# A graph-attention kernel: ring of four split-weight buffers, residual sums by DMA, mean by an opening matmul

**Trace summary.** One profiled execution on the slowest core, in us unless ns is written; L12 is line 12 of the kernel. 1 busy time (PEld: TensorE's weight loads), 2 busy tenths in 40 slices (PEclk: granted clock), 3 DMA queues, 4 the chain that ended last, 5 costly groups with the idle time before them and its releaser, 6 DMA issues.

```text
span 1903.8 us, 38522 instructions
## 1 busy us (share of the span) xinstructions
PE 1818.4 (96%) x13952; PEld 1746.8 (92%) x13952; DVE 1734.2 (91%) x2915; ACT 1249.3 (66%) x2993; POOL 657.0 (35%) x1018
## 2 busy tenths in 40 slices
PE   5899999999999999999999999999999999999997
PEld 3899999989999899998999999999999989999897
DVE  5889989898998989989899998999989899898997
ACT  4657657685666856667576675777657676576754
POOL 1523506244151532506234062441615325162000
PEclk9899999999999999999999999999999999999999
DMA  6642210263112721136211461114601345000101
GB/s 148 74 45 46 24 35 29 40 120 48 37 32 37 138 29 43 37 56 112 23 46 34 64 114 12 48 40 72 110 1 54 49 93 75 18 7 12 45 23 34
DMA packets 58365, 100.12 MB, mean 53 GB/s; under 512 B 3904, under 2 KB 49728, under 8 KB 54080
## 3 DMA queue, kind: packets, MB, share of 16 engines
q0 software_dynamic: 4608, 33.56, 17.9%
q1 hardware_dynamic: 53568, 64.11, 10.7%
HBM read 181.40 MB, written 16.91 MB: 104 GB/s over the span
## 4 chain that ended last, share of the span: by engine, by line
PE 79%; DVE 14%; ACT 3%; issue 3%; DMA 0%; SPq 0%; DVEq 0%; ACTq 0%
PE acc L784 22%; PE acc L786 21%; PE acc L785 21%; PE ps_w L746 11%; DVE g_lo L401 6%; DVE g_full L386 4%; PE ps_h L734 3%; ACT g_hi L648 2%; PE acc L746 1%; PE ps_h L767 1%; DVE expy L490 1%; DVE stat L415 1%; DVE xres L495 1%; ACT wh L637 1%; ACT acc_sb L667 0%
## 5 line engine op out<-in xcount | busy, mean ns | idle before, releaser
L784 PE MATMUL acc<-v_hi,g_hi 128*128 128x258 f32 x4096 | 1206.6, 295 | 54.2 <-DVE g_lo L401 53.4
L786 PE MATMUL acc<-v_hi,g_lo 128*128 128x258 f32 x4096 | 1159.4, 283 | 0.0
L785 PE MATMUL acc<-v_lo,g_hi 128*128 128x258 f32 x4096 | 1157.2, 283 | 0.0
L648 ACT ACTIVATE g_hi<-g_full 128x1024 fp32r<-128x1024 f32 x512 | 542.1, 1059 | 581.9 <-PE acc L786 535.2
L784 PEld LDWEIGHTS acc<-v_hi,g_hi 128*128 128x128 f32 x4096 | 775.0, 189 | 81.4 <-DVE g_lo L401 76.3
L785 PEld LDWEIGHTS acc<-v_lo,g_hi 128*128 128x128 f32 x4096 | 776.6, 190 | 2.2
L786 PEld LDWEIGHTS acc<-v_hi,g_lo 128*128 128x128 f32 x4096 | 774.3, 189 | 0.0
L386 DVE SCALAR_TENSOR_TENSOR g_full<-beta_b,r_col,adj_t 128x512 f32<-128x512 f32 x1024 | 738.6, 743 | 7.7 <-DVE alone L466 0.3
L401 DVE TENSOR_TENSOR g_lo<-g_full,g_hi 128x1024 fp32r<-128x1024 f32 x512 | 624.5, 1220 | 114.5 <-ACT g_hi L648 99.7
L344 POOL TENSOR_TENSOR vareps<-moment,eps 128x1 f32<-128x1 f32 (+1 forms) x244 | 123.5, 506 | 769.1 <-DVE moment L421 766.6
L746 PE MATMUL ps_w<-wcat,hcol 128*128 128x258 f32 x960 | 248.3, 381 | 0.0
(11 more groups left out here) (60 smaller groups left out, 1084.9 us busy)
## 6 DMA issues: line engine op xcount, KB each, us to landing
adj_t<-in_adj POOLq DMA_DIRECT2D x32, 1024.0 KB, 13.2
xres<-in_x SPq DMA_DIRECT2D x32, 512.0 KB, 11.0
out_x<-xres SPq DMA_DIRECT2D x32, 512.0 KB, 5.3
beta_b<-beta_rows SPq DMA_DIRECT2D x16, 768.0 KB, 4.2
x_in<-in_x SPq DMA_DIRECT2D x96, 128.0 KB, 2.0
beta_b<-beta_rows SPq DMA_DIRECT2D x16, 256.0 KB, 3.6
wcat<-in_L_gnn_W SPq DMA_DIRECT2D x2, 256.0 KB, 6.9
g_full<-in_L_gnn_a SPq DMA_DIRECT2D x2, 256.0 KB, 7.8
```

The costliest lines, as they stand in the source:

```text
L648: nc.scalar.activation(g_hi[:, s % GS, :, :], g_full[:, s % GS, :, :], ACT.Copy).then_inc(g_hi_made, 1)
L784: nc.tensor.matmul(acc[t][:, 0:FW], hi, v_hi[:, kt, :], start=(kt == 0), stop=False)
L785: nc.tensor.matmul(acc[t][:, 0:FW], hi, v_lo[:, kt, :], start=False, stop=False)
L786: ins = nc.tensor.matmul(acc[t][:, 0:FW], lo, v_hi[:, kt, :], start=False, stop=(kt == T - 1))
```

**Old kernel.**

- time, median of 3 runs: 1905.93 us (1905.44 to 1906.72)
- profiled execution, own time and span: 1905.82 us, 1903.8 us
- TensorE matmul busy: 1818.4 us (96%), 13952 instructions
- VectorE busy: 1734.2 us (91%)
- ScalarE busy: 1249.3 us (66%)
- GpSimd busy: 657.0 us (35%)
- mean granted TensorE clock: 0.993
- TensorE's waits for `g_lo` (line 401): 53.4 us, 83 times, the longest 8.6
- DMA store of a chunk of 512 KB, issue to landing: 5.3 us

**Computes.**

```python
h = jnp.maximum(_layernorm(x, axis=-1), 0.0)
Wh = h @ W                              # 2048 x 256
f1, f2 = Wh @ a1, Wh @ a2
e = leaky_relu(f1[:, :, None] + f2[:, None, :], 0.2)
attention = softmax(where(adj > 0, e, -big), axis=-1)   # a row without edges: the mean of Wh
x = x + attention @ Wh                  # layer 0;  layer 1: x + elu(attention @ Wh)
```

**Modification.** The split weights `g_hi` and `g_lo` get four buffers instead of two (`GS`), while `g_full` keeps two (`GF`). One adjacency of four chunks is held instead of two, and its chunks are loaded within the phase. ScalarE issues the next rounding copy ahead of the evictions, and two of the four accumulators alternate between two banks. The predicated copy of the mean goes: each accumulator is opened by a matmul of a constant of 2^-95 with the mean, and the values are raised by exp(40), so that the mean shows only in rows without edges. The residual is added by a DMA that accumulates, issued by GpSimd; what it adds is made by ScalarE (layer 0) or by ScalarE and VectorE (layer 1, the ELU in two passes instead of four). The maximum over all nodes is spread by one matmul of a diagonal instead of a transpose and a matmul, and the tile stages on TensorE and ScalarE stand one step later.

```diff
-    GS = 2
+    GF = 2
+    HS = 3
+    GS = 4
+    LAST = (2, 3, 0, 1)
+    ADJ_OWN = {4: 2, 10: 3}
+    ADJ_NEXT = {15: 0, 20: 1}
...
-    FACTOR_AT = REDUCE_AT + 1
-    EXP_AT = FACTOR_AT + 2
+    LEVEL_AT = REDUCE_AT + 2
+    EXP_AT = LEVEL_AT + 1
...
+            def chunk_add(ph, c):
+                if ph.layer == 0:
+                    pool.wait_ge(z_made, 16 * ph.graph + 4 * c + 4)
+                    wait(pool, res_loaded[c], 16 * ph.graph)
+                else:
+                    pool.wait_ge(elu_made, 16 * ph.graph + 4 * c + 4)
+                pool.dma_start(xres[:, ph.parity, TC * c:TC * c + TC, :], expy[:, :, :],
+                               accum_op=ALU.add).then_inc((out_added if ph.layer else x1_added)[c], 16)
...
             def edge_rest(ph, s):
                 k = STEPS * ph.p + s
                 dve.wait_ge(g_hi_made, k + 1)
                 wait(dve, pair_done, k - GS + 1)
-                nc.vector.tensor_tensor(g_lo[:, s % GS, :, :], g_full[:, s % GS, :, :],
+                nc.vector.tensor_tensor(g_lo[:, s % GS, :, :], g_full[:, s % GF, :, :],
                                         g_hi[:, s % GS, :, :].bitcast(F32), ALU.subtract).then_inc(g_lo_made, 1)
...
+            def mean_rest(n, odd):
+                dve.wait_ge(mean_kept, n + 1)
+                nc.vector.scalar_tensor_tensor(
+                    out=mean_r[LOW:LOW + 1, odd, 0:F], in0=ps_h[LOW:LOW + 1, 0, 0:F], scalar=1.0 / N,
+                    in1=mean_r[LOW:LOW + 1, odd, 0:F].bitcast(F32), op0=ALU.mult, op1=ALU.subtract).then_inc(mean_low, 1)
...
             def chunk_end(ph, c, q):
                 if q == 1:
                     dve.wait_ge(acc_kept, 4 * k + 4)
-                    nc.vector.tensor_scalar(alone[:], acc_sb[:, :, F + 1], 0.0, None,
-                                            ALU.is_equal).then_inc(fix_steps, 1)
-                if q == 2:
-                    nc.vector.copy_predicated(
-                        acc_sb[:, :, 0:FV], alone[:].unsqueeze(2).broadcast_to([P, TC, FV]),
-                        wh_mean[:, ph.odd, :].unsqueeze(1).broadcast_to([P, TC, FV])).then_inc(fix_steps, 1)
-                if q == 3:
-                    dve.wait_ge(fix_steps, 3 * k + 2)
-                    nc.vector.reciprocal(rden[:], acc_sb[:, :, F]).then_inc(fix_steps, 1)
-                if q in (4, 5) and ph.layer == 0:
...
-                        nc.vector.scalar_tensor_tensor(out=row, in0=acc_sb[:, t, 0:F], scalar=rden[:, t:t + 1],
-                                                       in1=row, op0=ALU.mult, op1=ALU.add).then_inc(x1_made, 1)
-                if q in (5, 7) and ph.layer == 1:
...
+                    nc.vector.reciprocal(rden[:], acc_sb[:, :, F]).then_inc(rden_made, 1)
+                if q in (4, 5) and ph.layer == 1:
+                    lot = (2 * q - 8, 2 * q - 7)
+                    dve.wait_ge(exp_made, j + lot[1] + 1)
+                    both = expy[:, lot[0]:lot[0] + 2, :]
+                    nc.vector.tensor_scalar(both, both, 1.0, -1.0, ALU.min, ALU.add).then_inc(low_made, 2)
...
+                        nc.vector.scalar_tensor_tensor(
+                            out=expy[:, t, :], in0=acc_sb[:, t, 0:F], scalar=rden[:, t:t + 1], in1=expy[:, t, :],
+                            op0=ALU.mult, op1=ALU.max).then_inc(elu_made, 1)
...
             def phase(ph):
                 for s in range(STEPS):
                     c, q = s // NQ, s % NQ
                     late, at = before(ph, c)
+                    edge_high_ahead(ph, s)
                     if q == 0 and late is not None:
                         acc_keep(late, at)
-                    edge_high_ahead(ph, s)
...
             def attend(ph, s, i):
-                for t in range(TC):
+                k = NC * ph.p + c
+                for t in LAST if kt == T - 1 else range(TC):
                     if kt == 0:
-                        wait(pe, acc_kept, 4 * (NC * ph.p + c) + t - 3)
+                        wait(pe, acc_kept, 4 * (k - 2 if t < 2 else k - 1) + LAST.index(t) + 1)
+                        nc.tensor.matmul(bank(c, t)[:, 0:FW], tiny_r[:], mean_r[:, ph.odd, :], start=True, stop=False)
...
-                    nc.tensor.matmul(acc[t][:, 0:FW], hi, v_hi[:, kt, :], start=(kt == 0), stop=False)
+                    nc.tensor.matmul(bank(c, t)[:, 0:FW], hi, v_hi[:, kt, :], start=False, stop=False)
```

More of the change, by code:

```diff
@@ L32 @@
 FLOOR = -80.0
+RAISE = 40.0
+TINY = 2.0 ** -95
+LOW = 32
 class Phase:
@@ L40, in __init__ @@
         self.prev = self.next = None
-        self.adj_at = {}
         self.x_kept = False
@@ L86, in sem @@
             return ctx.enter_context(nc.semaphore(name))
-        adj_t = sb("adj_t", [P, 2, NC, T, CH], U8)
+        adj_t = sb("adj_t", [P, NC, T, CH], U8)
         xres = sb("xres", [P, 2, T, F])
         x_in = sb("x_in", [P, XS, F])
-        hrow = sb("hrow", [P, 2, F])
+        hrow = sb("hrow", [P, HS, F])
         hcol = sb("hcol", [P, K2, P])
@@ L104, in gat_kernel @@
         hmean_b = sb("hmean_b", [P, K2, P])
-        wh_mean = sb("wh_mean", [P, 2, FV])
+        mean_r = sb("mean_r", [P, 2, FW], F32R)
+        tiny_r = sb("tiny_r", [P, P], F32R)
+        raise_b = sb("raise_b", [P, 1])
         acc_sb = sb("acc_sb", [P, TC, FW])
-        expy = sb("expy", [P, 2, F])
+        expy = sb("expy", [P, TC, F])
         beta_r = sb("beta_r", [T, P])
@@ L120, in gat_kernel @@
         fmax = sb("fmax", [P, 1])
-        fmax_top = sb("fmax_top", [1, 1])
+        diag = sb("diag", [P, P])
         fmax_all = sb("fmax_all", [P, 1])
@@ L127, in gat_kernel, with bank @@
         beta_c = sb("beta_c", [P, T])
-        alone = sb("alone", [P, TC], U8)
         rden = sb("rden", [P, TC])
         acc = [pb(f"acc{t}", [P, 512]) for t in range(TC)]
+        acc_odd = [pb(f"acc_odd{t}", [P, 512]) for t in range(2)]
         ps_h = pb("ps_h", [P, K2, P + P])
         ps_w = pb("ps_w", [P, 512])
+        def bank(c, t):
+            return acc_odd[t] if t < 2 and c % 2 else acc[t]
         lead_h = [acc[t][:, :].rearrange("p (k i) -> p k i", k=K2) for t in range(2)]
@@ L170, in gat_kernel @@
         mean_kept = sem("mean_kept")
+        mean_low = sem("mean_low")
         beta_stored = sem("beta_stored")
@@ L182, in gat_kernel @@
         acc_kept = sem("acc_kept")
[L183 to L187, removed]
+        rden_made = sem("rden_made")
+        z_made = sem("z_made")
+        exp_made = sem("exp_made")
+        low_made = sem("low_made")
+        elu_made = sem("elu_made")
+        x1_added = [sem(f"x1_added{c}") for c in range(NC)]
+        out_added = [sem(f"out_added{c}") for c in range(NC)]
         block = ctx.enter_context(nc.Block())
@@ L325, in _, with adj_load @@
         def _(pool):
-            def adj_load(graph, parity, c):
-                pool.dma_start(adj_t[:, parity, c, :, :], adj[graph, c, :, :, :]).then_inc(adj_loaded[c], 16)
+            def adj_load(graph, c):
+                pool.dma_start(adj_t[:, c, :, :], adj[graph, c, :, :, :]).then_inc(adj_loaded[c], 16)
             nc.gpsimd.memset(ones[:], 1.0)
@@ L332, in _ @@
             nc.gpsimd.memset(zero[:], 0.0)
+            nc.gpsimd.memset(raise_b[:], RAISE)
             nc.gpsimd.memset(ident_f[:], 0.0).then_inc(consts_made, 1)
@@ L359, in phase @@
                         tile_rstd(ph.next.p, TILE_AT[s])
-                    if s in ph.adj_at:
-                        wait(pool, g_made, COLS * ph.p + 2 * s + 2)
-                        adj_load(*ph.adj_at[s])
+                    late, at = before(ph, s // NQ)
+                    if late is not None and s % NQ == (6 if late.layer else 4):
+                        chunk_add(late, at)
+                    if s in ADJ_OWN:
+                        wait(pool, g_made, COLS * ph.p + 2 * s)
+                        adj_load(ph.graph, ADJ_OWN[s])
+                    if ph.next is not None and s in ADJ_NEXT:
+                        pool.wait_ge(g_made, COLS * ph.p + 2 * s)
+                        adj_load(ph.next.graph, ADJ_NEXT[s])
             for t in range(0, T, TC):
@@ L366, in _ @@
                 if t == 0:
-                    adj_load(0, 0, 0)
+                    adj_load(0, 0)
             pool.wait_ge(beta_in_012, 16)
-            for c in range(1, NC):
-                adj_load(0, 0, c)
+            adj_load(0, 1)
             program(pool, phase)
+            chunk_add(closing()[1], NC - 1)
         @block.vector
@@ L523, in phase @@
                             reduce(ph.next.p)
-                        if s == FACTOR_AT:
-                            top(ph.next.p)
-                        if s == FACTOR_AT + 1:
+                        if s == LEVEL_AT:
                             arguments(ph.next.p)
+                        if s == SPREAD_AT + 1:
+                            mean_rest(ph.next.p, ph.next.odd)
                         if s >= REST_AT:
@@ L542, in weight_columns @@
                             dve.wait_ge(wcat_made, 4 * n + 2 * k + i + 1)
```

(103 more changed lines are left out.)

71 lines of the change are left out of this document (23 added, 48 removed).

**Predicted.** TensorE was taken to set the pace where the change acts, VectorE only in the last phase. Openings +31 us, waits for g_lo -42 and the end +3 made -8 us: 1898 us, range 1884 to 1912.

**Outcome.** Run time stayed within half a per cent, down by 0.31%.

The changed kernel takes 1899.41 us (1899.05 to 1901.22, 8 runs), the kernel before 1905.68 us beside it: a ratio of 0.9969 with a 95% interval of 0.9958 to 0.9980. That is 6.3 us or 0.31% faster; 1898 us had been forecast.

A forecast was written before the change was run, and what follows sets the result against it.

The forecast's parts named there:

- Up to three steps ahead: In the four-buffer ring, rounding and g_lo may run up to three steps ahead of TensorE instead of one.
- The openings at 31 us: 256 opening matmuls, 16 in each of 16 phases, lie on TensorE's path at 0.12 us each: +31 us.
- Waits of 42 us to go: Of TensorE's 53.4 us of waits for g_lo, 42 go, the last phase's among them.
- The sum: Openings +31 us, 42 us of waits gone, +3 us at the end: -8 us, giving 1898 us.
- The end: After the last ELU the accumulating DMA costs 5.3 us, the shorter ELU returns about 2: +3 us.
- Little of VectorE's relief lies on the path: Little of VectorE's removed copy (84.0 us), layer 0 residual adds (55.1) and ELU residual adds (48.1) lies on the path.
- The way to the other side: At phase boundaries waits are throughput, the ring is drained, only 20 us go: 1920 us; chance of slower 0.28.
- The last phase: Without tile work beside the attention, VectorE leads there: busy 110.39 of 114 us against TensorE's 106.35.

**Why the forecast came true: a ring that paid for the openings.**

**The main cause.** The change gains 6.3 us as the difference of two large terms. Four buffers of the split weights instead of two (the ring), with the evictions moved behind the next rounding copy (the order), give 28.6 us. The openings, one matmul more for each accumulator and 256 in all, cost 21.5 us in the kernel without these two. All the rest of the change comes to about nothing. The chain of kernels, each from the third row on differing from the one above by one thing:

| kernel | us | ratio to before, 95% |
|---|---|---|
| before | 1904.3 to 1905.7 | 1 |
| changed, two buffers, evictions ahead, no openings | 1906.52 | 1.0011 (1.0001 to 1.0021) |
| the same with the openings | 1928.06 | 1.0124 (1.0105 to 1.0142) |
| and with four buffers | 1905.91 | 1.0008 (0.9998 to 1.0017) |
| and with evictions behind the rounding copy, the changed kernel | 1899.41 | 0.9969 (0.9958 to 0.9980) |

So the openings cost 21.5 us, the ring gives 22.2 and the order 6.5. With the evictions behind the rounding copy the ring alone is worth 40 us (1939.48 to 1899.41), as that order costs 11.4 us with two buffers. The runs without openings also have evictions of 474 to 481 ns instead of 385 to 390 on ScalarE, so the openings may cost a little more. ScalarE's rounding copy, `g_hi`, shows what the ring did: before the change ScalarE stood idle ahead of it 535.2 us until TensorE freed a buffer, 523.7 us with two buffers, openings and evictions ahead, and in the changed kernel it waits for VectorE instead (175.5 us).

**"Up to three steps ahead": one or two.** The forecast let rounding (`g_hi`, ScalarE) and the rest part of the weights (`g_lo`, VectorE) run three steps ahead of TensorE with four buffers. In the trace VectorE finished `g_lo` while TensorE was one step behind in 402 of the 512 steps and two behind in 110, never three; before it was always one. ScalarE finished `g_hi` three steps ahead in 2 of 512. Whether three buffers would do as well was not tried.

**The openings at 31 us: too dear.** The forecast charged 256 openings with the 0.12 us between two matmuls, all on the path. It held that TensorE sets the pace wherever the change acts. Beside tile work (the preparing of the next phase; a phase is one layer of one graph, 32 steps in 4 chunks) that is so: four openings made step 16 of layer 1's phases 0.49 us longer (4.47 us against 3.98 without them). In steps where VectorE is the slower engine they only fill a wait: step 0 of layer 0's phases takes 3.47 us with them and 3.46 without. Taking them out of the changed kernel saved 17.6 us, out of the kernel with two buffers and the evictions ahead 21.5.

**Waits of 42 us to go: too many.** The wait of TensorE for `g_lo` fell from 53.4 to 29.1 us, by 24.3; 8.6 of the 53.4 were the first wait of the run, which the change did not shorten (9.0 after). In the last phase, which the forecast counted in, 5.3 of 7.7 us went. Without openings the changed kernel shows 34.5 us of these waits and stands 22.9 us under the kernel before (1881.85 against 1904.77).

**The sum came out by luck.** All but the openings had been forecast to give 39 us (42 of waits less 3 at the end) and gave 22.9; the openings had been forecast at 31 us and took 17.6. Both terms were too large by a similar share, so that their difference held: -8 forecast, -5.3 by these two measured terms, -6.3 in the changed kernel beside the kernel before.

**The end: +3 forecast, +1.4 measured.** From the last matmul to the end it was 11.1 us and is 12.5. The forecast priced the accumulating DMA as a store of 5.3 us and took 2 us off for the shorter ELU. The last such DMA landed 4.5 us after its issue (5.3 in the median of all 64), so that the store is issued 4.8 us after the last ELU; and from the last eviction to the end of the last ELU it is 3.9 us now and was 7.2, so 3.4 are given back.

**"Little of VectorE's relief lies on the path": more than that.** The predicated copy put back on a spare tile with its comparison, 93.8 us of VectorE time, cost 41 us with four buffers and 26.6 with two (1939.48 to 1966.07 us, evictions behind the rounding copy). In half of the phases it stood two steps earlier there than before the change, so these costs are higher than its old place would have. Nor does the ring depend on the copy being gone: with it put back, four buffers instead of two still saved 25.8 us. Each is worth more beside the other.

In the kernel with two buffers, evictions ahead and no openings, VectorE is 114 us less busy and the time is level with the kernel before (1906.52 against 1905.03 us). The steps of the two traces show that the relief was gained and lost again (us, mean of six phases; the tile work of steps 3 to 26 prepares the next phase):

| steps | before | two buffers, evictions ahead, no openings |
|---|---|---|
| layer 0, step 2, where the predicated copy stood | 4.67 | 3.46 |
| layer 1, step 31, where the second half of an ELU stood | 4.73 | 3.39 |
| layer 0, steps 4 and 5, where the ELU stands now | 7.94 | 9.03 |
| layer 0, the other steps 3 to 26 | 80.59 | 81.30 |
| layer 1, steps 3 to 26 | 88.49 | 89.29 |

Two steps bound by VectorE get 1.2 and 1.3 us shorter; the ELU's new place takes 1.1 back, and the other steps beside tile work take 0.7 and 0.8. In these the first tile's transposes (0.22 us) now stand in step 3 instead of step 2; what makes up the rest was not taken apart.

**The way to the other side** (the boundaries of phases are throughput, the ring runs empty, only 20 us of waits go, 1920 us) was nearer in its waits than the forecast, with 24.3 us measured, and wrong by the same openings at 31 us. VectorE still sets the pace at the ends of a phase, and the copy put back cost its time there and nothing beside tile work. But the ring and the lighter VectorE work made these steps shorter: steps 0 to 2 by 1.3 and 1.45 us, steps 27 to 31 by 1.5 and 0.7.

**The last phase was named, rightly.** The forecast let VectorE lead in the last phase, by a row that holds 34 us of the phase ahead; in the last phase alone the two engines were busy about equally long (96.57 and 96.19 us), and TensorE waited 7.7 us for `g_lo`. The phase went from 102.7 to 97.3 us with its 16 openings, so nearly all of the net gain falls there; the other 15 phases gain 1.7 us together, their 240 openings included.

**A loss that the forecast had not.** In layer 0's phases steps 4 and 5 grew from 3.96 and 3.98 us to 4.39 and 4.65, and not because of the openings (4.38 and 4.64 us in the changed kernel without them). The ELU of the chunk before now falls on two neighbouring steps on which VectorE also makes v_lo, the rest part of the values. The timeline of the changed kernel shows such a step in the last phase (start us, us, engine, line):

```profile
1804.24 0.42 DVE L491 TENSOR_SCALAR expy<-expy 128x512 f32<-128x512 f32 x1
1804.70 0.88 DVE L494 SCALAR_TENSOR_TENSOR expy<-acc_sb,rden,expy 128x256 f32<-128x256 f32 x2
1805.50 0.69 DVE L469 TENSOR_TENSOR v_lo<-wh,v_hi 128x514 fp32r<-128x514 f32 x1
...
1806.10 1.41 DVE L411 SCALAR_TENSOR_TENSOR g_full<-beta_b,r_col,adj_t 128x512 f32<-128x512 f32 x2
1807.43 1.22 DVE L426 TENSOR_TENSOR g_lo<-g_full,g_hi 128x1024 fp32r<-128x1024 f32 x1
```

Without a pause it is 4.41 us from the first line's start to the last one's end, and TensorE's steps there take 4.32. Spreading the ELU further was not tried.

**What stays open.** No run takes the moved tile stages, the sums by DMA and the ELU on neighbouring steps apart, so the 0.7 to 0.8 us that steps beside tile work lost are not put down to one of them. Nor was it tried whether ScalarE's 331.3 us of waits ahead of the copies of the projections keep the ring from filling further.

**What to carry to other kernels.**

A deeper ring between engines and less work on the engine that feeds it help each other: here each was worth 26 us without the other and 40 to 41 us beside it, so measure both alone and together. Look in the trace how far ahead the feeding engines really run, as four buffers held at most two finished steps of `g_lo` here. Price an added matmul by the engine's spacing only in steps where that engine sets the pace: elsewhere it fills waits, and 256 matmuls here cost 17.6 or 21.5 us instead of 31. Ask of VectorE's work in which step it stands: the same copy cost nothing beside tile work and over a microsecond at the start of a phase. And an order of work that helps with four buffers can hurt with two (6.5 us gained, 11.4 lost), so ring and order are to be tried together.

**What the hardware showed.**

The DMA traffic rose from a mean of 53 to 88 GB/s, as the adjacency is now loaded once for each phase (64 loads instead of 32) and the sums go by DMA, and VectorE's two largest groups did not slow down: `g_full` took 743 ns before and 747 after, `g_lo` 1220 and 1221. The Trainium skill, in "SBUF — State Buffer", section "SBUF: two separate sides", says that a DMA cannot be slowed by a compute operation, and vice versa; these two means agree for the second half of that.

The idle time in the view of waits is a lower bound. With the VectorE copy put back the visible waits of TensorE grew by 32 us and the time by 41; in that run two attention matmuls in a row started 127.7 ns apart on average, in the changed kernel 124.4 ns. A matmul of this shape is 0.28 us long in the profile where the next starts 0.12 us after it, so a shorter pause than the difference can be counted as busy.
